# Each chunk of the adjacency matrix by four transfers of 32 partitions in place of one of 128

**Trace summary.** One profiled execution on the slowest core, in us unless ns is written; L12 is line 12 of the kernel. 1 busy time (PEld: TensorE's weight loads), 2 busy tenths in 40 slices (PEclk: granted clock), 3 DMA queues, 4 the chain that ended last, 5 costly groups with the idle time before them and its releaser, 6 DMA issues.

```text
span 1790.0 us, 27772 instructions
## 1 busy us (share of the span) xinstructions
PE 1502.0 (84%) x8602; PEld 1242.0 (69%) x8602; DVE 1289.7 (72%) x1825; ACT 1231.7 (69%) x3027; POOL 550.5 (31%) x499
## 2 busy tenths in 40 slices
PE   3243456788898889999998999999999999996797
PEld 2133355677677778778886788888888888883586
DVE  4555567778787787887877878777876776865554
ACT  3555577788788778777884777777777777765153
POOL 1000011122222222222222455555555554544011
PEclk9866778999999999999999999999999999997699
DMA  8999999999998888777786777777777777743173
GB/s 270 356 331 332 361 313 350 336 339 343 315 320 284 280 273 276 240 236 230 218 261 183 209 224 223 223 227 215 217 219 226 221 226 213 219 145 118 54 231 122
DMA packets 235480, 446.55 MB, mean 249 GB/s; under 512 B 9545, under 2 KB 27081, under 8 KB 235361
## 3 DMA queue, kind: packets, MB, share of 16 engines
q1 hardware_dynamic: 229328, 426.18, 75.7%
q0 software_dynamic: 6032, 18.90, 2.8%
HBM read 424.07 MB, written 20.97 MB: 249 GB/s over the span
## 4 chain that ended last, share of the span: by engine, by line
PE 58%; DVE 14%; DMA 12%; ACT 9%; issue 5%; POOL 2%; SPq 0%; ACTq 0%; DVEq 0%; POOLq 0%
PE turned L569 20%; DMA a_ring<-in_adj 12%; PE acc L584 10%; PE acc L586 9%; PE acc L585 9%; DVE lo L1019 5%; ACT xns L859 4%; ACT hi L845 3%; PE bank_b L708 2%; DVE part L1023 2%; DVE lnx L1123 1%; PE bank_c L702 1%; ACT s_hi L851 1%; PE bank_c L701 1%; PE bank_c L700 1%
## 5 line engine op out<-in xcount | busy, mean ns | idle before, releaser
L1019 DVE TENSOR_TENSOR lo<-turned,hi 128x1024 fp32r<-128x1024 f32 x544 | 658.7, 1222 | 316.9 <-ACT hi L845 315.7
L569 PE MATMUL turned<-ident,a_ring 128*128 128x128 f32 x4352 | 589.3, 280 | 224.9 <-DMA a_ring<-in_adj 178.7
L569 PEld LDWEIGHTS turned<-ident,a_ring 128*128 128x128 f32 x4352 | 520.2, 144 | 331.4 <-DMA a_ring<-in_adj 160.4
L845 ACT ACTIVATE hi<-turned 128x1024 fp32r<-128x1024 f32 x544 | 548.9, 1018 | 238.9 <-PE turned L569 238.5
L1409 POOL TENSOR_TENSOR s_lo<-sup,s_hi 128x512 fp32r<-128x512 f32 x256 | 331.1, 1294 | 988.3 <-ACT s_hi L851 988.3
L584 PE MATMUL acc<-hi,s_hi 128*128 128x512 f32 x1024 | 455.1, 444 | 2.9 <-issue 2.0
L586 PE MATMUL acc<-hi,s_lo 128*128 128x512 f32 x1024 | 412.0, 402 | 0.0
L585 PE MATMUL acc<-lo,s_hi 128*128 128x512 f32 x1024 | 410.9, 401 | 0.0
L859 ACT ACTIVATE xns<-a_ring 128x512 bf16<-128x512 f32 x512 | 316.8, 622 | 77.9 <-DMA a_ring<-in_adj 70.7
L1023 DVE TENSOR_REDUCE part<-a_ring 128x2 f32<-128x1024 f32 (+1 forms) x256 | 304.1, 1212 | 65.1 <-DMA a_ring<-in_adj 65.0
L586 PEld LDWEIGHTS acc<-hi,s_lo 128*128 128x128 f32 x1024 | 197.8, 193 | 45.2
(11 more groups left out here) (221 smaller groups left out, 935.4 us busy)
## 6 DMA issues: line engine op xcount, KB each, us to landing
a_ring<-in_adj SPq DMA_DIRECT2D x376, 1024.0 KB, 6.0
a_ring<-sw_dram SPq DMA_DIRECT2D x16, 1024.0 KB, 5.7
sw_dram<-sw POOLq DMA_DIRECT2D x55, 256.0 KB, 5.5
x_in<-in_x SPq DMA_DIRECT2D x32, 256.0 KB, 7.1
out_x<-expd POOLq DMA_DIRECT2D x16, 256.0 KB, 2.9
sw<-in_L_ffn_hy_in_w SPq DMA_DIRECT2D x9, 256.0 KB, 8.0
sw_dram<-sw SPq DMA_DIRECT2D x9, 256.0 KB, 2.0
sw<-in_L_ffn_hy_out_w SPq DMA_DIRECT2D x4, 256.0 KB, 8.6
```

The lines of the kernel that those rows point to most:

```text
L569: ins = pe.transpose(turned[h][:, at:at + P], a_ring[:, n % RING, t, col:col + P], ident[:, :])
L845: act.activation(hi[:, 2 * (m % 2) + h, :], turned[h][:, :], ACT.Copy).then_inc(hi_done, 1)
L1019: dve.tensor_tensor(lo[:, slot, :], turned[h][:, :], hi[:, slot, :], ALU.subtract).then_inc(lo_done, 1)
```

**Timings so far.**

- time, median of 2 runs: 1788.56 us (1786.66 to 1790.45)
- span of the profiled execution: 1790.0 us
- PE, DVE, ACT, POOL busy: 84%, 72%, 69%, 31%
- moved by DMA: 446.55 MB, mean 249 GB/s
- queue of SyncE's transfers: 229328 packets, 426.18 MB, 75.7% of 16 engines
- chain that ended last, by engine: PE 58%, DVE 14%, DMA 12%, ACT 9%, issue 5%

**Computes.**

```python
# x (8192, 128), adj (8192, 8192), all f32
def gnn(x, adj, W):
    A_hat = adj + eye(8192)
    d = sum(A_hat, axis=1) ** (-0.5)
    A_norm = d[:, None] * A_hat * d[None, :]
    return relu(A_norm @ (x @ W.T))

x = x + gnn(layernorm(x), adj, gnn_W)
# ffn: softmax over 64 slices of 8 heads for each row, slice tokens (64 x 512),
# a small sequence model over the 64 tokens, and the tokens spread back by the
# same softmax weights, then an output projection to 128 columns
x = x + ffn(layernorm(x), ...)
```

**Change tried.**

`load` and the loads of the last stage issue four transfers, each for 32 partitions of the slot, in the order of quadrants 0, 2, 1, 3. Each adds 16 to the slot's semaphore, so the readers wait for multiples of 64 in place of 16. Addresses, bytes and the length of the rows are unchanged.

```diff
             def load(n, slot, K, J):
-                sp.dma_start(a_ring[:, slot], a_rows[K][:, :, bass.ds(J * CH, CH)]).then_inc(a_in[slot], 16)
+                for q in (0, 2, 1, 3):
+                    sp.dma_start(a_ring[q * 32:(q + 1) * 32, slot], a_rows[K][q * 32:(q + 1) * 32, :, bass.ds(J * CH, CH)])\
+                        .then_inc(a_in[slot], 16)
...
                 for r, n, m in LAST_BLOCKS[:RING]:
                     sp.wait_ge(t_done, lin(2 * (m - RING + 1), 2 * RING, g))
-                    sp.dma_start(a_ring[:, n % RING], sw_rows[r + RING * g]).then_inc(a_in[n % RING], 16)
+                    for q in (0, 2, 1, 3):
+                        sp.dma_start(a_ring[q * 32:(q + 1) * 32, n % RING], sw_rows[r + RING * g][q * 32:(q + 1) * 32])\
+                            .then_inc(a_in[n % RING], 16)
...
                 if h == 0:
-                    pe.wait_ge(a_in[n % RING], lin(16 * (n // RING + 1), 16, g))
+                    pe.wait_ge(a_in[n % RING], lin(64 * (n // RING + 1), 64, g))
...
             def row_sums(c, g=0):
-                act.wait_ge(a_in[c.n % RING], lin(16 * (c.n // RING + 1), 16, g))
+                act.wait_ge(a_in[c.n % RING], lin(64 * (c.n // RING + 1), 64, g))
...
             def row_sums(c, g=0):
-                dve.wait_ge(a_in[c.n % RING], lin(16 * (c.n // RING + 1), 16, g))
+                dve.wait_ge(a_in[c.n % RING], lin(64 * (c.n // RING + 1), 64, g))
```

**Outcome.** The edit cost 11.4% of the run time.

The kernel after takes 1994.0 us (median of 2 runs, 1987.36 to 2000.64), against 1788.56 before: ratio 1.1143, 95% interval 1.1047 to 1.1238. The profiled execution has a span of 1985.7 us, 195.7 more than the 1790.0 of before.

The account below looks back on a forecast made before the run. The prediction took transfers to bound the first 700 us and TensorE the later part. At 265 GB/s the early 223 MB take 841 us, 141 more: 1789 + 141 = 1930 us, range 1780 to 2180.

Parts of the forecast that it names:

- the later need of 221 GB/s: After the early stretch: TensorE is the limit at a DMA share of 0.76, and this need still fits after the change.
- The rate: First 700 us: a fifth off the early rate, to 265 GB/s; 223 MB take 841 us, 141 us more.
- The lower bound, 221 GB/s: Rate of the late transfers, taken as lower end of the span up to 335 GB/s in which the estimated 265 lies.
- Three suspects in one term: Early loads: writes into a quarter of the partitions, a quarter of the rows between completions, four times the completions; together 141 us.
- Issues: Issuing queue, each chunk: three added issues of about 0.37 us, 1.5 us in all, under 3.1 us of transfer; no limit.
- The rivals: Whole kernel: slower case some 2150 us, faster case 1730, no gain 1790; over 2% faster 0.12, within 2% 0.20.
- a fall to 221 GB/s throughout: All loads: 446.55 MB at 221 GB/s take 2020 us, with the last stages some 2150; no chance of its own.
- The hope on the other side: Early loads: interleaved quarters keep 335 GB/s, a third of 178.7 us waits goes, 1730 us (over 2% faster: 0.12).

**Why the prediction was right in direction and range, and too small in size.**

The prediction was 1930 us, range 1780 to 2180, slower with a chance of 0.68. The measured time is 1994.0 us, ratio to before 1.1143 (1.1047 to 1.1238).

**The main cause.** A transfer of 32 neighbouring partitions is written more slowly than one that spans the whole slot, although all 16 DMA engines are kept busy, and the kernel's first 700 us are bound by the loads. From 100 to 500 us the median 2 KB packet of the loads took 132 ns in place of 84, and the first 223 MB took 191 us longer. With the same four transfers, 248144 packets and 426.26 MB, but each over all 128 partitions, the kernel took 1783.1 us. With only the written partitions put apart (q, q+4, q+8, ... for what the quadrant reads; the rows then lie in other partitions than the result needs, and the work is the same) it took 1827.1 us; with only the read rows put apart it stayed near the change, at 2010.7 us. So it is the destination, not the number of transfers and not the source. Why a packet to neighbouring partitions takes longer isn't seen in the traces.

**What bounds the kernel.** The prediction put the whole loss into the first 700 us, in which TensorE's waits for chunks lie, and held that the later need of 221 GB/s would still be met. That was right. The 223 MB of the first 700 us took 891 us after the change, 191 of the span's 195.7 us more; from 1300 to 1500 us TensorE was busy for 199.5 of 200 us at 220 GB/s, as before (199.7 us, 221 GB/s).

**The rate: the step that was mis-sized.** The prediction took a fifth off the 335 GB/s of full feed and let all of the first 223 MB run at 265 GB/s, 841 - 700 = 141 us more. The measured term is 891 - 700 = 191 us, at 250 GB/s. The slip is in what the fifth was taken from: before the change these 223 MB didn't run at 335 but at 318 GB/s on average, so that 265 is only 17% less, where the measured fall is 21%. A fifth off 318 GB/s gives 254 GB/s, 877 us and a loss of 177 us. That a fifth comes near is luck: the prediction chose it between two rates and no row gave it. The lower bound, 221 GB/s, was no bound either: late in the kernel the loads wait for TensorE, so that it is a need and not a limit.

**Three suspects in one term.** The prediction named the quarter of the partitions that each transfer writes, fewer rows between completions, and four times the completions, and didn't part them. Only the first has an effect, and not by the number of partitions: 32 partitions spread over all 128 kept most of the rate (1827.1 us in all), 64 neighbouring ones lost more than 32 (2063.1 us). The 18816 added packets would each have had to take 384 ns to explain the change. The 4-byte packets, of which they are, took 14 ns on average. With as many packets over 128 partitions the engines' time fell from 21680 to 20091 us.

**Issues.** It reckoned 1.5 us for four issues of a chunk, under the 3.1 us of its transfer, and so no limit. That held for transfers over all 128 partitions: with four of them, at 432 ns for the median issue (1.7 us for a chunk), the early rate was 346 and 337 GB/s, where it had been 335 and 332.

**The rivals.** The prediction feared a fall to 221 GB/s throughout, and 2150 us. The rate came near in the worse order: quadrants issued as 0, 1, 2, 3 did the work of the first 700 us in 960 us, at 233 GB/s, and the kernel took 2067.1 us, much as with two transfers of 64 partitions (2063.1). The time of 2150 us was too long by its own sum, which divides all 446.55 MB by 221 GB/s and then adds the last stages, whose bytes are among them. The last 180 us of before moved 23 MB; the other 423 MB at 221 GB/s and these 180 us make 2095 us.

The change itself, in the order 0, 2, 1, 3, took 1994.0 us. When neighbours in the queue lie in different halves, it seems that part of the writes of one overlaps with the other's. How they overlap isn't seen in the traces and stays an inference. The hope on the other side, full rate because the queued quarters interleave, failed: the alternating order gave back about 70 us of some 275, not all.

The Trainium skill (SBUF — State Buffer, Door 1: The DMA port swizzle) puts partitions 0 to 63 on one set of 8 ports and 64 to 127 on the other, so that 64 partitions get the same rate as 32, with about 218 GB/s as the asymptote for 8 ports. The runs agree: quadrants 0 and 1 in a row behave as one half, and with halves the matrix came in at 221 GB/s (169 transfers of 0.524 MB in 400 us), a little above that figure, and with all other transfers at 230 and 231 GB/s. The same page (section "Can I just issue two DMAs to hit both halves?") has two transfers to partitions 0 and 64 at 6% over one. The trace agrees: in the stretch of the same work the alternating order moved 250 GB/s and the other order 233, 7% less.

**Something the prediction left out.** TensorE's granted clock over the stretch of equal work, a mean of its two levels (1.2 and 2.4 GHz), went from 0.88 to 0.83 of the higher one, and its busy time from 470 to 505 us for the same instructions, between idle waits that became longer. We read it as a result of the loss and not as a cause: in the stretch TensorE was idle for 386 of 891 us (230 of 700 before), while the DMA share was 1.06. No run holds the clock fixed.

**What to carry to other kernels.**

Let each load span all 128 partitions. If it must be cut, cut it along the bytes of a partition (here by row of the slot: four transfers of 256 KB, 1783.1 us), not along the partitions (1994.0 us). If it can only be cut along the partitions, let neighbours in the queue go to different halves of 64: quadrants 0, 2, 1, 3 and not 0, 1, 2, 3 (2067.1 us). To price such a change, find the stretches in which the DMA share is near 1 and TensorE waits for a landing; the loss is their bytes over the new rate less the time they took before (take their mean rate, here 318 GB/s, and not the peak of 335), and stretches that need less than that rate don't move.

**What the runs showed of the hardware that was not expected.**

- Two transfers of 64 partitions were slower than four of 32 in alternating order, 2063.1 against 1994.0 us, with half the transfers. The order in the queue weighed more than the number.
- Four times as many transfers cost nothing as long as each spanned 128 partitions: 0.9956 of before (0.9938 to 0.9974), so even 0.4% less, with 346 GB/s from 100 to 300 us in place of 335. Why it is faster wasn't tested.
- A high DMA share doesn't tell a high rate. With narrow transfers it was 1.06 at 250 GB/s over the first 891 us; before, 0.94 at 318 GB/s over the first 700. The share adds up the times of packets, and each data packet took longer (136 ns on average over the whole span, 104 before).
